# Where the next image's statistics, normalising and stacking are done

### Which function is being tuned?

```python
# layer 0: group norm, attention over 4 expert kernels, 3x3 convolution
x = x + _L0_conv_ref(_gn(x), conv_w, att_w1, att_w2)
# layer 1: group norm, dual-tree complex wavelet transform,
# two complex block-diagonal mixings of the bands with a relu between, inverse transform
x = x + _L1_conv_ref(_gn(x), w1, w2, b1, b2)

def _gn(v, G=32, eps=1e-5):
    g = v.reshape(B_, G, C_ // G, H_, W_)
    return ((g - mean(g)) / sqrt(var(g) + eps)).reshape(v.shape)
```

### What was edited?

The statistics of the next image's chunks move from the steps of the first mixing to the banks of the convolution. The small steps on them (moments, variance) move into the first mixing. Normalising, rounding, splitting and stacking move from the second mixing to the first inverse, one chunk at each of its steps; GpSimd does the splits of two chunks behind each of its four low copies. SyncE issues store, stacking and load of a step in turn.

```diff
--- before.py
+++ after.py
@@ -244,7 +244,7 @@
 
             def measure_loads(n, nn):
 
-                for q in range(NCH + 1):
+                for q in range(NCH + 2):
                     if q >= 2:
                         sp.wait_ge(S["bst_done"], nn * 2 * NCH + 2 * (q - 1))
                     else:
@@ -260,21 +260,22 @@
                         sp.dma_start(xs[64 * part:64 * part + 64, r0:r0 + CH, :],
                                      xring[64 * f:64 * f + 64, q % 2, part, :, :]).then_inc(xs_in[q % 2], 16)
 
-            def split_loads(n, nn):
-                sp.wait_ge(S["bst_done"], (nn + 1) * 2 * NCH)
-                load_chunk(n, NCH + 1)
-                for q in range(NCH + 2, 2 * NCH):
-                    stack_chunk(nn, q - NCH - 2)
-                    load_chunk(n, q)
-                stack_chunk(nn, NCH - 2)
-                stack_chunk(nn, NCH - 1)
+            def store_one(n, u, p, e, slot):
+                sp.wait_ge(S["o_ready"], u * NE + e + 1)
+                sp.dma_start(outv[bass.ds(n, 1), :, bass.ds(e * EG + p * PC, EG), :].rearrange("a h c w -> (a h) c w"),
+                             O[:, slot, :, :]).then_inc(o_out[slot], 16)
 
             def store(n, u, p):
-                def one(e, o, t):
-                    sp.wait_ge(S["o_ready"], u * NE + e + 1)
-                    sp.dma_start(outv[bass.ds(n, 1), :, bass.ds(e * EG + p * PC, EG), :].rearrange("a h c w -> (a h) c w"),
-                                 O[:, o % 2, :, :]).then_inc(o_out[o % 2], 16)
-                pairs(sp, 0, NE, one)
+                pairs(sp, 0, NE, lambda e, o, t: store_one(n, u, p, e, o % 2))
+
+            def store_and_split(n, u, p, after, nn):
+
+                for e in range(NE):
+                    store_one(n, u, p, e, e % 2)
+                    if e < NCH:
+                        stack_chunk(nn, e)
+                    if e + 2 < NCH:
+                        load_chunk(after, NCH + e + 2)
 
             for s in range(2):
                 sp.sem_inc(o_out[s], 16)
@@ -297,8 +298,7 @@
             with sp.Fori(0, B) as b:
                 nxt = (b + 1) % B
                 measure_loads(nxt, b + 1)
-                store(b, b * UNITS, 0)
-                split_loads(nxt, b + 1)
+                store_and_split(b, b * UNITS, 0, nxt, b + 1)
                 store(b, b * UNITS + 1, 1)
             for s in range(2):
                 sp.wait_ge(xs_in[s], (B + 1) * 64 * XS_CHUNKS[s])
@@ -610,9 +610,13 @@
                     pe.wait_ge(S["g_chain"], b * G_LINKS + G_ROWS)
                     mm(PS[:, 5, C:2 * C], ones32[0:C, :], gd[:, :, :].rearrange("p a g -> p (a g)"), start=True,
                        stop=True).then_inc(S["scale_row"], 1)
-                mixing(u0, 0, scale_row, lambda: None)
-
-                inverse(u0, 0, lambda: group_moments(b + 1),
+                def next_moments():
+
+                    pe.wait_ge(S["g_chain"], (b + 1) * G_LINKS)
+                    group_moments(b + 1)
+                mixing(u0, 0, scale_row, next_moments)
+
+                inverse(u0, 0, lambda: None,
                         lambda: pe.wait_ge(S["a_chain"], (b + 1) * A_LINKS + A_MOMENTS + 1))
                 mixing(u1, 1, lambda: None, lambda: attention_hidden(b + 1))
                 inverse(u1, 1, lambda: attention_logits(b + 1),
@@ -685,7 +689,7 @@
                 copy(xring[:, slot, 0, :, 1:1 + W], source.rearrange("p (r w) -> p r w", r=CH))\
                     .then_inc(S["chunk_hi"], 1)
 
-            def mixing(u, p, nn):
+            def mixing(u, p):
                 z_full(u, p, 0, False, quads=1 if p == 0 else JG)
                 z_full(u, p, 1, banks=Z_SECOND)
                 r_full(u, p, 0, False)
@@ -696,13 +700,8 @@
                     y_hi(u, g - 2)
                     if first:
                         rp_hi(u, 0)
-                        if p == 1:
-                            ring_hi(nn, 0, 0, xc[:, 1, :], None)
                     if o == 2:
                         rp_hi(u, t + 1)
-                    if p == 1 and o % 2 == 1:
-                        e = o // 2
-                        ring_hi(nn, t * 2 + 1 + e, 1 - e, xc[:, e, :], t + e)
                 for o in range(4):
                     step(2 + o, o, 0, o == 0)
                 pairs(act, 2, NG, step, unroll=4, skip=1)
@@ -712,7 +711,7 @@
                 if p == 0:
                     t_hi(u + 1, 0, NEXT_BANKS[0])
 
-            def inverse(u, p, small):
+            def inverse(u, p, nn, small):
                 i_hi(u, 0)
                 for e in range(NE - 1):
                     if p == 0:
@@ -722,6 +721,7 @@
                     if p == 0:
                         for s in next_steps(e)[2:]:
                             t_hi(u + 1, s, NEXT_BANKS[s % 2])
+                        ring_hi(nn, e, e % 2, xc[:, (e + 1) % 2, :], e // 2 if e >= 2 else None)
                     if e == 0:
                         small()
 
@@ -749,10 +749,10 @@
                 for s in range(NS1):
                     t_hi(u0, s, S1_BANKS[s % 4])
                 act.wait_ge(S["g_chain"], b * G_LINKS + G_SCALES)
-                mixing(u0, 0, b + 1)
-                inverse(u0, 0, lambda: None)
-                mixing(u1, 1, b + 1)
-                inverse(u1, 1, lambda: expo(b + 1))
+                mixing(u0, 0)
+                inverse(u0, 0, b + 1, lambda: None)
+                mixing(u1, 1)
+                inverse(u1, 1, b + 1, lambda: expo(b + 1))
 
 
         @block.vector
@@ -961,7 +961,7 @@
                                        1.0 / (S5 * S5), crow[0:H, c0:c0 + EG].unsqueeze(2).to_broadcast([H, EG, W]),
                                        ALU.mult, ALU.add).then_inc(S["o_ready"], 1)
 
-            def mixing(u, p, nn, scales, between, first_written=None):
+            def mixing(u, p, scales, between, first_written=None):
 
 
                 if p == 0:
@@ -971,12 +971,6 @@
                 z_split(u, 1, 1, False)
                 scales[0]()
                 r_hi(u, 0, 0, False)
-                if p == 0:
-                    measure(nn, 0, 0, 0, 1)
-                    measure(nn, 1, 0, 1, 1)
-                else:
-                    normalise(nn, 1, 4)
-
                 def step(g, o, t, reuse=True):
                     z_split(u, g, o % 2)
                     if not reuse:
@@ -986,11 +980,6 @@
                     y_lo(u, g - 2)
                     if o == 1:
                         rp_full(u, p, t + 1)
-                    e = o // 2
-                    if p == 0:
-                        measure(nn, g, 1 - e, o % 2, t + 1 + e)
-                    elif o % 2 == 0:
-                        normalise(nn, e, t + 5)
                 for o in range(4):
                     step(2 + o, o, 0, o > 0)
                 between()
@@ -1003,15 +992,13 @@
                 if p == 0:
                     t_lo(u + 1, 0, NEXT_BANKS[0])
 
-            def inverse(u, p, small):
-
-                if p == 1:
-                    small(-1)
+            def inverse(u, p, nn, small):
+
+                small(-1)
                 i_lo(u, 0)
-                if p == 0:
-                    small(-1)
                 for e in range(NE - 1):
                     if p == 0:
+                        normalise(nn, (e + 1) % 2, 4 + (e + 1) // 2)
                         for s in next_steps(e)[:2]:
                             t_lo(u + 1, s, NEXT_BANKS[s % 2])
                     i_lo(u, e + 1)
@@ -1073,9 +1060,15 @@
             with dve.Fori(0, B) as b:
                 u0, u1, nn = b * UNITS, b * UNITS + 1, b + 1
                 v.tensor_scalar(m0d[:], k["diag"][0:C, :], GM[0:C, :], None, ALU.mult).then_inc(S["m0_diag"], 1)
-                pairs(dve, 0, NCONV - 2, lambda kk, o, t: conv(b, kk, o))
+
+                def bank(kk, o, t):
+                    conv(b, kk, o % 2)
+                    measure(nn, kk, o // 2, o % 2, t + 1)
+                pairs(dve, 0, NCONV - 2, bank, unroll=4)
                 conv(b, NCONV - 2, 0)
+                measure(nn, NCONV - 2, 0, 0, NCH // 2 + 1)
                 conv(b, NCONV - 1, 1, True)
+                measure(nn, NCONV - 1, 0, 1, NCH // 2 + 1)
                 glink = chain("g_chain", G_LINKS, b)
                 gn1 = gn1_steps(b, glink)
                 for s in range(NS1):
@@ -1089,17 +1082,18 @@
                     gn1_rows(b, glink)
                     glink.last()
                 dve.wait_ge(S["g_chain"], b * G_LINKS + G_SCALES)
-                mixing(u0, 0, nn, (lambda: gn1_columns(glink), rows), lambda: None,
+
+                def columns():
+                    gn1_columns(glink)
+                    moments(nn, link)
+                mixing(u0, 0, (columns, rows), lambda: variance(nn, link),
                        lambda: dve.wait_ge(S["z_first"], b + 1))
-                moments(nn, link)
 
                 def small0(e):
                     if e == -1:
-                        variance(nn, link)
-                    if e == 5:
```

(29 more changed lines are left out.)

### What did one profiled run look like?

The page is one execution under the profiler, slowest core; times in us unless marked ns, Lnnn a source line. Parts: engine busy times, 40 slices in busy tenths (PEclk is TensorE's granted clock), DMA queues, the critical chain, the costliest instruction groups (busy, mean ns, idle before and its releaser), DMA issues.

```text
span 4631.2 us, 162588 instructions
## 1 busy us (share of the span) xinstructions
PE 4013.5 (87%) x63044; PEld 3392.5 (73%) x63044; DVE 3007.2 (65%) x4756; ACT 2141.5 (46%) x3740; POOL 1612.1 (35%) x1193
## 2 busy tenths in 40 slices
PE   6888898888988889888898888988888888898988
PEld 5767686776867778677786776777777777677876
DVE  4865838667386673856738577485774847748477
ACT  2544525445254552535535355353553535535354
POOL 3334413344143341433424233242332423334233
PEclk9999999999999999999999999999999999999999
DMA  3120211202012021120202202021120211202112
GB/s 86 40 75 21 67 28 43 72 24 67 24 47 68 25 69 25 50 61 25 70 25 55 56 27 71 25 59 50 28 73 23 60 47 30 73 25 63 40 34 73
DMA packets 197166, 222.82 MB, mean 48 GB/s; under 512 B 135184, under 2 KB 166816, under 8 KB 196512
## 3 DMA queue, kind: packets, MB, share of 16 engines
q1 hardware_dynamic: 196640, 215.51, 18.2%
HBM read 108.49 MB, written 51.38 MB: 35 GB/s over the span
## 4 chain that ended last, share of the span: by engine, by line
issue 43%; PE 27%; POOL 25%; DVE 2%; POOLq 1%; ACT 1%; SPq 0%; DMA 0%; DVEq 0%
POOL R L1139 7%; PE PS L455 6%; POOL Y L1131 5%; PE PS L478 5%; POOL xring L1143 4%; POOL RP L1149 4%; POOL TL L1158 4%; PE PS L345 4%; PE PS L441 3%; PE PS L468 3%; PE PS L450 2%; PE PS L464 2%; PE PS L359 1%; PE PS L363 1%; PE PS L419 1%
## 5 line engine op out<-in xcount | busy, mean ns | idle before, releaser
L345 PEld LDWEIGHTS PS<-w,xs 128*128 (+1 forms) x13500 | 952.2, 99 | 135.8 <-issue 96.9
L345 PE MATMUL PS<-w,xs 128*128 128x192 f16 (+2 forms) x13500 | 979.3, 233 | 68.2 <-issue 58.5
L1139 POOL TENSOR_TENSOR R<-rt,R 128x672 f16<-128x672 f32 x416 | 613.7, 1475 | 933.4 <-DVE R L929 933.4
L763 DVE TENSOR_TENSOR x<-PS,x 112x512 f32 (+1 forms) x224 | 154.9, 692 | 835.5 <-ACT Y L635 780.3
L412 PE MATMUL PS<-m2w,R 128*64 128x64 f16 x10752 | 332.4, 201 | 359.0 <-DVE Y L763 242.4
L412 PEld LDWEIGHTS PS<-m2w,R 128*64 128x64 f16 x10752 | 251.1, 113 | 528.7 <-issue 359.2
L398 PE MATMUL PS<-Z,m1w 64*128 64x336 f16 x5376 | 511.1, 313 | 120.9 <-DVE Z L921 61.8
L629 ACT CAST x<-PS 112x512 f32 (+1 forms) x224 | 131.1, 585 | 879.8 <-PE PS L345 879.8
L763 DVE TENSOR_TENSOR Z<-zt,Z 128x672 f16<-128x672 f32 x448 | 508.0, 1134 | 15.4
L655 ACT ACTIVATE rt<-PS,k_b 128x672 f32<-128x672 f32 x448 | 368.1, 822 | 320.8 <-POOL R L1139 317.3
L763 DVE TENSOR_TENSOR I<-PS,I 112x896 f16<-112x896 f32 x256 | 279.4, 1091 | 337.0 <-ACT I L676 337.0
(11 more groups left out here) (125 smaller groups left out, 7899.2 us busy)
## 6 DMA issues: line engine op xcount, KB each, us to landing
xc<-in_x SPq DMA_DIRECT2D x448, 224.0 KB, 3.5
xs<-xring SPq DMA_DIRECT2D x476, 114.0 KB, 2.3
out<-O SPq DMA_DIRECT2D x256, 196.0 KB, 2.5
Y<-in_x SPq DMA_DIRECT2D x14, 224.0 KB, 5.3
k_cw<-in_cw SPq DMA_DIRECT2D x1, 1152.0 KB, 5.2
zt<-in_m1raw SPq DMA_DIRECT2D x1, 256.0 KB, 2.7
rt<-in_m2raw SPq DMA_DIRECT2D x1, 128.0 KB, 2.5
k_m1s<-in_m1s SPq DMA_DIRECT2D x1, 128.0 KB, 2.7
```

What stands on the lines that cost most here:

```text
L345: i = mm(PS[:, 6 + slot, lo * C:(hi + 1) * C], xsw[:, bass.ds((kk * ROWS + row) * WP + dx, LW)], w16[:, part, w0:w0 + (hi - lo + 1) * C], ...
L763: return v.tensor_tensor(o, a, b_, op)
L1139: v.tensor_tensor(bands(slot, 1), rt[:, :, :, :], bands(slot, 0), ALU.subtract).then_inc(S["r_lo"], 1)
```

### How fast was the old version?

| what | before |
|---|---|
| time, median of 3 | 4632.49 us (4622.72 to 4635.01) |
| profiled execution | 4633.0 us, its span 4631.2 us |
| TensorE busy | 4013.5 us, 87% |
| VectorE busy | 3007.2 us, 65% |
| ScalarE busy | 2141.5 us, 46% |
| GpSimd busy | 1612.1 us, 35% |
| convolution of one image (2050.6 to 2115.5 us) | 64.9 us, TensorE busy 61.77, VectorE 10.60 |
| load of half a chunk, issue to landing | 3.5 us, its issue 0.504 us |

### What happened to the run time?

The edit cost 1.1% of the run time.

The changed kernel takes 4673.84 us (median of 4 runs, 4669.04 to 4692.34) against 4627.60 us before (4 runs beside it, 4622.69 to 4635.01): ratio 1.0106, 95% interval 1.0073 to 1.0139. It is slower by about 46 us, 1.1% or 2.9 us an image. The profiled execution took 4671.57 us, its span is 4669.8 us.

What follows compares the result with a forecast made beforehand. The prediction took VectorE to set the pace in both mixings. Its terms, -4 - 12 + 11 = -5 us for each of 16 images, about -75 us, gave 4560 us, between 4465 and 4670.

Steps and rivals of the forecast that it cites:

- 4 from the first mixing: First mixing: 14 statistics leave VectorE, small links of about 1.6 us come in; a gain of 4 us an image.
- 12 from the second: Second mixing: normalising, GpSimd splits and ScalarE's rounding leave; the stage falls to about 57 us, a gain of 12 us.
- 11 in the first inverse: First inverse: TensorE loses about 11 us an image as VectorE's normalising, ahead of its evictions, waits for chunk loads.
- the sum had 11 us: First inverse: low copy 1.85, split 2.1, stacking issue 2.4, two load issues 1.1 and landing 3.5 add to 11 us.
- VectorE's first wait: First inverse, third chunk: VectorE wants the data at 2205.3, but it lands at about 2212.6.
- The loss at the first stall: First inverse, third chunk: TensorE can run ahead about one step of 4.9 us, so it loses about 4 us.
- in both mixings VectorE sets the pace: Both mixings: VectorE, busy 59.16 of 65.00 us in the first and 61.22 of 69.50 in the second, limits them.
- Right: the convolution: Convolution: the statistics land where VectorE is nearly idle, so they cost nothing.
- The sum misses: Whole kernel: -4 - 12 + 11 = -5 us for each of 16 images, about -75 us.
- The other side as forecast: First inverse stalls unhidden (18 us), mixings yield only 13: +5 us an image, 4710 us; chance of slower 0.30.

### Why was the prediction wrong?

The forecast was 4560 us, 5 us an image faster: 4 from the first mixing, 12 from the second, less 11 in the first inverse. (Over 16 images that is 80 us; the 75 of the forecast is a small slip.) The kernel took 4673.84 us, 2.5 to 2.9 us an image slower.

- **The main cause: the first inverse waits for loads, +14.1 us an image.** Normalising the third chunk needs a load into a buffer whose old chunk must first be split, which GpSimd did behind its low copy, and stacked. VectorE waited 22.1 us for such loads in one image (8.52, 1.17, 7.63, 1.00 and 3.77), with TensorE's evictions queued behind it. With only the loads left out and all the added work kept, the stage went from 50.5 back to 36.2 us and the kernel to 4407.3 us (one run); with only the splits put ahead of the low copies it went to 41.2 us and the kernel to 4514.6. The growth adds up: the loads cost 14.4 us, the added work 0.7 us, and the small links on the statistics, which the change takes out of this stage, give 0.95 us back, a gain that the forecast had left out.
- **The waits themselves were forecast well.** From the low copy to the landing of the load the sum had 11 us, the trace has 11.8; VectorE's first wait was put at 7.3 us and was 8.5; TensorE ran on for 4.75 us after VectorE had stopped, against 4.9. The loss at the first stall was put at 4 us, though 7.3 less 4.9 is 2.4; measured it was 5.2, because TensorE began again only 1.43 us after the load had landed, behind the normalising and an eviction. In all TensorE waited 11.2 us in this image, 9.4 to 11.3 over the images, against the 11 forecast.
- **The step that failed in the first inverse: the 11 us counted waiting alone, and had no term for the clock after it.** TensorE idled 5.2 and 4.4 us in the two long waits; its granted clock fell to 0.50, and it worked at 1.2 GHz for about 4.8 and 4.6 us behind them. The same work took 39.9 us in this image against 35.6 us where the loads were left out, so the clock cost about 4.3 us an image. The Trainium skill (TensorE: Matmul & The Clock Gate, Part 1) describes a gate that halves the clock by recent activity; the trace agrees with 0.50 after the waits, and with 1.00 over the whole stage where the loads were left out and TensorE waited 0.8 us in the image that was read.
- **The step that failed in the first mixing: "in both mixings VectorE sets the pace", so that 8.5 us less work for it gives 4 us.** It gave 0.03. With the 14 statistics alone taken out the stage went from 66.93 to 66.19 us; the small links that the change puts in took even that back (66.87 with both). A busy share of 59 of 65 us was read as time to be won. In the first part of the stage, some 25 us in which GpSimd also makes low copies, VectorE stayed full without the statistics (23.9 of 24.9 us busy), because its other instructions took longer (a cast of `Z` 0.96 us instead of 0.74). In the rest its busy time did fall (29.0 to 25.6 us in one image), but the part became only 0.8 us shorter. TensorE's wait for the low part of `Y` was 6.5 us with the statistics and 7.7 without. For the rest the traces suggest the loop through the one pair of PSUM banks (3.41 us a turn, before and after) as the limit; that was not tested by taking it away, and what limits the first part is open.
- **Right in number: the second mixing**, 12.0 us forecast and 11.99 measured. Whether it was VectorE that set the pace there was not tested: normalising, rounding and splitting left it together. **Right: the convolution**; the statistics cost nothing there (75.24 and 75.57 us in the two kernels that moved only them, 75.58 before).
- The sum misses by the 4 us of the first mixing and the 3 us of the first inverse; with either one alone the kernel would still have come out 1 to 2 us an image faster. The other side as forecast, stalls not hidden at all, is not what happened: of VectorE's 22.1 us of waits TensorE lost 11.2.

### What carries over to other kernels?

When work moves into a stage where an engine is idle, draw the refill loop of its buffers through every engine's queue, and count what stands ahead of each link: here one instruction order on GpSimd was worth 159 us, while the added work itself cost 0.7 us an image. GpSimd was not even busy then: it stood idle, waiting for the input of its low copy, and for the last 2.5 us of that wait the chunk to be split behind the copy was ready. An in-order engine that waits for a load also holds back the evictions behind it, so load early enough or place the waiting instruction behind what others need. The Trainium skill (DMA: Bandwidth & Descriptors, Rules for kernel authors) says to issue a load early and wait late. The landing of 3.5 us here is what there is to hide, yet a load cannot be early when its buffer is held by split and stacking. And before pricing work taken off a busy engine, look at what the others wait for, and at which of its instructions run longer beside another engine: here 8.5 us came off an engine that was busy 90% of a stage, and the stage lost 0.74 us.

### What did the runs show of the hardware?

- Waiting cost TensorE twice here: after waits of 5.2 and 4.4 us it went on at half clock for over 4 us each time, so 9.6 us of waits came with about 4.3 us more for the same matmuls. With the splits put ahead TensorE's longest wait in a stage was 2.1 to 3.4 us, and the clock still fell in most images, though not in all: the first inverse took 39.25 us where it stayed at 1.00 and 43.36 us where its mean was 0.92.
- Some of VectorE's instructions took longer beside GpSimd. In the first mixings of the kernel without the statistics, the 160 subtractions that make the low part of `Z` with no GpSimd instruction beside them took 0.857 to 0.860 us, the 64 with one 1.48 to 1.58 us.
- VectorE's normalising of 128x896 took 0.746 us (median) in the first inverse and 1.168 us in the second mixing. In the changed kernel the 96 that ran with no GpSimd instruction beside them took 0.734 to 0.748 us, the 16 with one 1.44 to 1.75 us. In the second mixing before, all 112 had one beside them, and they took 0.74 to 1.18 us. GpSimd's split took 1.83 us against 2.09; in the first inverse it stayed at 1.82 to 1.84 us even where VectorE was busy throughout, so what lengthened it in the second mixing is not shown.
